# A delta-rule scan in blocks: output pieces summed in PSUM, keys and values scaled by VectorE

## The chip, the cores and the metric

One Trainium2 chip, all 8 of its cores. Each core runs the same program on its own inputs, without messages to the others. The metric is the device time of the slowest core in microseconds, from the first instruction to the last. Each core has five engines with queues of their own that work in order: TensorE (PE in the rows; its weight loads are PEld), VectorE (DVE), ScalarE (ACT), GpSimd (POOL) and SyncE (SP), which issues transfers. They wait for each other by semaphores alone.

## What is computed

One layer: half a feed-forward block with looked-up weights, an attention block, and half a feed-forward block again. The change is in the attention block, in its scan over time. For each of 16 heads (N = 16, D = 128):

```python
def step(S, inp):
    q_t, k_t, v_t, a_t, b_t = inp
    sk = jnp.einsum('ndq,nq->nd', S, k_t)
    err = sk - v_t
    S = S * a_t[:, :, None] - (b_t[:, None] * err)[:, :, None] * k_t[:, None, :]
    o_t = jnp.einsum('ndq,nq->nd', S, q_t)
    return (S, o_t)
S0 = jnp.zeros((N, DV, DQ), dtype=q.dtype)
_, o = lax.scan(step, S0, xs)
```

`k_t`, `v_t`, `q_t` come from projections with a short convolution, `a_t` and `b_t` (beta) from sigmoids. Afterwards the output is normalised, gated and projected. There are 4 sequences of 512 tokens; two cores share one, each puts out 256 tokens.

## The kernel before

The function `scan` lies between the projections and `out_ffn`, from about 470 to 1061 us of the profiled execution. It takes 512 tokens in 16 *supers* of 32 (`SUP`), each of 4 blocks of 8 tokens (`NB`, `BLK`), and the 16 heads in two groups (`GR`). Only the last 8 supers, 8 to 15, put out tokens (`is_q`, `nq` counts them): they carry queries beside the keys, so they do more. A core with the first half of a sequence has zeros in supers 0 to 7.

Within a super `c` the blocks come one after the other, for both groups in turn. VectorE solves a block: `begin` (L1339 to L1343) adds what came before, `mult`, `total`, `lower` and `finish` (L1355 to L1387) solve the 8 x 8 triangle and write W, the weighted result. TensorE turns W (`turn_w`, L1155), ScalarE copies it to SBUF, and TensorE applies it to the later blocks (`cross`, L1111, with ScalarE's mask, then `correct`, L1162). The next block's `begin` waits for that. At the end of a super `correct_super` (L1175) hands over to the next one, `update` (L1191) makes the new state, and `add_update` (L1433) adds it on VectorE.

TensorE's program goes through 8 steps p in a super, two per block (p = 2 j + g). In steps 3 and 5 it also issues `z_start` of the next super (L1138), in steps 1 and 3 `cross_super` (L1123), in 4 and 5 it turns the next super's keys (`k_tiles`). `stay_busy` (L1197) issues multiplications of a constant tile that nobody reads; tables (`FILLS`, `FILLQ`, `FILL_CROSSED`) give their number for each step.

GpSimd prepares the following super in each iteration c, in this order: `o_mult(c - 1)` (L1051, the pieces of the output of the super before, times the solved values; eight of them), `decays(c + 1)` (L992, L996, and at its end the values times beta, L999), `solve_rows(c + 1)` (up to L1030), `state_decay` (L1060), `q_pairs(c + 1)` (L1038), and `keys(c + 2)` (L886: keys times beta into `kbq`, which TensorE multiplies in `cross` and `z_start`). Then VectorE adds the eight pieces of a super's output to `o` (`o_add`, L1425), spread over the blocks 1 and 2 of the next super.

SP issues the transfers, in order: for each c the load of c + 1 (L893 to L907: keys, decays a, beta b and, in query supers, q; it waits for all that read the buffers' former content), the Gram pieces (L915), the values (L924), a small round trip through memory (L942, L946) and `load_queries(c + 1)` (L929, 2 MB, which waits for `o_step`, counted by `o_add`). The load of a super c whose super c - 2 has queries waits, in L902, for `z_mm`, counted by `z_start`:

```python
if is_q(c - 2):
    for g in range(GR):
        sp.wait_ge(z_mm[g], c - 1)
```

At the start VectorE clears all tiles (`cleared`), which TensorE, ScalarE and GpSimd wait for, and GpSimd then makes decays, rows and keys of super 0.

The order on VectorE is written out by hand: in a block, `begin(c,0,j)`, products of group 0, slots `(j, "first", 2)` and `(j, "first", 4)`, `begin(c,1,j)`, the rest of both groups, with slots of `"second"`. `spare(c)` puts further work into these slots.

Of the kernel before, what the change touches and what calls it, by code (L numbers as in the profile page):

```python
# [734 lines left out]
def scan(nc, k_d, v_d, a_d, q_d, b_d, gk_d, gq_d, o, al_d):  # L735
# [4 lines left out]
    with ExitStack() as ctx:  # L740
# [50 lines left out]
        consts, cleared = sem("consts"), sem("cleared")  # L791
        CONSTS, CLEARED = 8, 13
# [11 lines left out]
        om_done, o_step = sem("om_done"), sem("o_step")  # L804
# [5 lines left out]
        def nq(c):  # L810

            return max(0, c - QSUP)
# [52 lines left out]
        FILLS, FILLQ = (4, 0, 6, 0, 5, 4, 2, 5), (3, 0, 5, 0, 4, 4, 2, 5)  # L865
# [9 lines left out]
        def keys(eng, c):  # L875

            u = c % 2
            eng.wait_ge(in_done[u], loads(c))

            if c >= 2:  # L880
                eng.wait_ge(x_mm, x_no(c - 2, XS - 1) + 1)
                if c >= 3:
                    eng.wait_ge(x_mm, xf_no(c - 3, GR - 1) + 1)
                for g in range(GR):
                    after(eng, z_mm[g], c - 2)
            eng.tensor_tensor(kbq[u][:, 0, :, :], k[u][:, :, :], b[u][:, 1, :, :], ALU.mult).then_inc(kb_done, 1)  # L886

        @block.sync
        def _(sp):
# [36 lines left out]
            def load_queries(c):  # L926
                u = c % 2
                after(sp, o_step, BLK * nq(c - 1))
                sp.dma_start(Gq[u][:, :, :, :, :], gq_d[c - QSUP:c - QSUP + 1].broadcast_to([P, NB, BLK, N, BLK])).then_inc(gq_in[u], 16)  # L929
# [21 lines left out]
        def _(pool):  # L951
# [18 lines left out]
            pool.wait_ge(cleared, CLEARED)  # L970

            def decays(c):
                u = c % 2
                if c >= 2:

                    for g in range(GR):
                        pool.wait_ge(wf_done[g], WFS * (c - 1))
                        pool.wait_ge(zf[g], NB * (c - 1))
                        if is_q(c - 2):
                            pool.wait_ge(os_done[g], NB * nq(c - 1))  # L980
                    pool.wait_ge(t_mm, al_no(c - 2) + 1)
                after(pool, de_done, c)
                after(pool, f_done, c)
                after(pool, n_step, 12 * (c - 1) + 6)
                after(pool, dq_done, PAIRS * nq(c))
                pool.wait_ge(in_done[u], loads(c))
                n = DP * c
                for s in range(BLK, 0, -1):
                    av = blocks(a[u][:, :, :])[:, :, :, s - 1:s]
                    after(pool, dp_step, n if s < BLK else 0)  # L990
                    dst = Dp[:, :, :, s - 2, s:] if s > 1 else D0[u][:, :, :, 1:]
                    pool.tensor_tensor(dst, Dp[:, :, :, s - 1, s:], av.broadcast_to([P, NB, N, BLK + 1 - s]), ALU.mult).then_inc(dp_step, 1)  # L992
                    n += 1
                for j in range(NB - 1, -1, -1):
                    pool.wait_ge(dp_step, n)
                    pool.tensor_tensor(suf[u][:, j, :], suf[u][:, j + 1, :], D0[u][:, j, :, BLK], ALU.mult).then_inc(dp_step, 1)  # L996
                    n += 1
                pool.wait_ge(v_in[u], 16 * (c // 2 + 1))
                pool.tensor_tensor(r[u][:, :, :], r[u][:, :, :], b[u][:, 0, :, :], ALU.mult).then_inc(r_done, 1)  # L999

            def solve_rows(c):

                u = c % 2
                pool.wait_ge(g_in, 16 * NB * (c + 1))
                pool.wait_ge(dp_step, DP * (c + 1))
                if c >= 2:
                    for g in range(GR):
                        pool.wait_ge(chain[g], CHAIN * (c - 1))
                n = 12 * c
                dec = Dp[:, :, :, :, :].rearrange("p j n s t -> p (j n) s t")  # L1010
                gram = Gr[:, :, :, :, :].rearrange("p t j n s -> p t (j n) s")
                for h in range(2):
                    kn = KN[u][:, h, :, :, :, :].rearrange("p j n t s -> p (j n) t s")
                    for t in range(1, HB):
                        at = HB * h + t
                        pool.tensor_tensor(kn[:, :, t, 0:t], gram[:, at - 1, :, HB * h:at], dec[:, :, HB * h:at, at], ALU.mult).then_inc(n_step, 1)
                pool.tensor_tensor(KF[u][:, :, :, :, :].rearrange("p j n t s -> p (j n) t s"),
                                   gram[:, HB - 1:, :, 0:HB].rearrange("p t n s -> p n t s"),
                                   dec[:, :, 0:HB, HB:BLK].rearrange("p n s t -> p n t s"), ALU.mult).then_inc(f_done, 1)
                f = KN[u][:, :, :, :, :, :].rearrange("p h j n t s -> p (h j n) (t s)")  # L1020
                pool.wait_ge(n_step, n + 6)
                pool.tensor_tensor(pq[:, :, 0:2], f[:, :, 9:15:5], f[:, :, 4:10:5], ALU.mult).then_inc(n_step, 1)
                pool.tensor_tensor(pq[:, :, 2:3], f[:, :, 14:15], f[:, :, 8:9], ALU.mult).then_inc(n_step, 1)
                pool.wait_ge(n_step, n + 8)
                pool.tensor_tensor(f[:, :, 8:14:5], f[:, :, 8:14:5], pq[:, :, 0:2], ALU.add).then_inc(n_step, 1)
                pool.tensor_tensor(f[:, :, 12:13], f[:, :, 12:13], pq[:, :, 2:3], ALU.add).then_inc(n_step, 1)
                pool.wait_ge(n_step, n + 10)
                pool.tensor_tensor(pq[:, :, 2:3], f[:, :, 13:14], f[:, :, 4:5], ALU.mult).then_inc(n_step, 1)
                pool.wait_ge(n_step, n + 11)
                pool.tensor_tensor(f[:, :, 12:13], f[:, :, 12:13], pq[:, :, 2:3], ALU.add).then_inc(n_step, 1)  # L1030
# [9 lines left out]
            def o_mult(c):  # L1040
# [4 lines left out]
                for lo, hi in ((0, NB),) if c < LAST else ((0, NB - 1), (NB - 1, NB)):  # L1045
                    for g in range(GR):
                        pool.wait_ge(r_out[g], NB * nq(c) + hi)
                    for s in range(BLK):
                        f = Gq[u][:, lo:hi, s, :, s:]
                        e = blocks(r[u][:, :, :])[:, lo:hi, :, s:s + 1]  # L1050
                        ins = pool.tensor_tensor(f, f, e.broadcast_to([P, hi - lo, N, BLK - s]), ALU.mult)  # L1051
                        if hi == NB:
                            ins.then_inc(om_done, 1)

            def state_decay(c, g):

                pool.wait_ge(al_ld, 16 * (c + 1))
# [3 lines left out]

            decays(0)
            solve_rows(0)
            pool.wait_ge(kb_done, 1)
            keys(pool, 1)
            for c in range(NSUP):
                if c and is_q(c - 1):
                    o_mult(c - 1)
                if c < LAST:
                    decays(c + 1)  # L1070
                    solve_rows(c + 1)
# [5 lines left out]
                if c + 2 < NSUP:  # L1077
                    keys(pool, c + 2)
# [3 lines left out]
        def _(pe):  # L1082
# [44 lines left out]
            def z_start(c, g):  # L1127
# [3 lines left out]
                pe.wait_ge(in_done[u], loads(c))  # L1131
                for i in range(GR):
                    after(pe, s_sum[i], SUMS * (c - 1))
# [59 lines left out]

            def stay_busy(n):
# [5 lines left out]
            pe.wait_ge(cleared, CLEARED)  # L1200
# [6 lines left out]
            for c in range(NSUP):  # L1207
                more = c < LAST
                for p in range(XALL if more else XS):
# [19 lines left out]
                    if more and p in (4, 5):  # L1229
                        k_tiles(c + 1, p - 4)  # L1230
                    stay_busy(FILL_CROSSED.get(p, 0))
                    if more and p in (1, 3):
                        cross_super(c, p // 2)
                    stay_busy((FILLQ if is_q(c) else FILLS)[p])

        @block.scalar
        def _(act):
# [51 lines left out]
            act.wait_ge(cleared, CLEARED)  # L1289
# [32 lines left out]
        def _(dve):  # L1322
            def at(c, j):
                return CHAIN * c + CH * j

# [90 lines left out]
            def o_add(c, s):  # L1416

                u = c % 2
                ov = blocks(o[:, nq(c), :, :])[:, :, :, s:]
                if s == 0:  # L1420
                    for g in range(GR):
                        dve.wait_ge(os_done[g], NB * nq(c + 1))
                dve.wait_ge(om_done, BLK * nq(c) + s + 1)
                after(dve, o_step, BLK * nq(c) + s)
                dve.tensor_tensor(ov, ov, Gq[u][:, :, s, :, s:], ALU.add).then_inc(o_step, 1)  # L1425
# [9 lines left out]
            dve.memset(busy[:, :], 1.0).then_inc(cleared, 1)  # L1435
            dve.memset(z0[:, :, :], 0.0).then_inc(cleared, 1)
            dve.memset(Dp[:, :, :, :, :].rearrange("p j n s t -> p (j n) (s t)")[:, :, 1::BLK + 2], 1.0).then_inc(cleared, 1)
            for u in range(2):
                dve.memset(KN[u][:, :, :, :, :, :], 0.0).then_inc(cleared, 1)
                dve.memset(D0[u][:, :, :, 0:1], 1.0).then_inc(cleared, 1)  # L1440
                dve.memset(suf[u][:, :, :], 1.0).then_inc(cleared, 1)
# [362 lines left out]
```

## Time and profile before

| | us |
|---|---|
| time, median of 3 runs (lowest, highest) | 1180.97 (1179.54, 1190.08) |
| the profiled execution's own time | 1188.26 |
| its span, first to last instruction, on the slowest core (core 3) | 1186.2 |
| spans of the 8 cores | 1152.8 to 1186.2 |
| busy: TensorE, VectorE, GpSimd, ScalarE | 995.9, 854.7, 745.5, 557.1 |

TensorE's share of busy time holds the `stay_busy` matmuls, 183.6 us in 593 of them over the whole kernel, so it says little. In a row of a timeline the number in brackets is the time for which the engine sat idle before the instruction, and behind the arrow stands what ended that; `x16` counts instructions of one kind that the timeline puts together. An fp32 matmul stands in the trace as two records.

### The profile page before, as it was taken

Reading aid. Unit: us, or ns where it says so; the run is one execution under the profiler, and the core shown is the slowest. Engines: PE = TensorE matmul, PEld = TensorE weight load, DVE = VectorE, ACT = ScalarE, POOL = GpSimd, SP = SyncE. Lnnn points to the kernel's source line nnn. Section 1 sums busy time; section 2 is a strip of 40 time slices with the busy share of each in tenths; the row PEclk is TensorE's granted clock in tenths of the full one; section 3 lists DMA queues with packets and bytes.
Section 4 is the critical chain, followed back from the end, with each engine's and each line's share of the span. In section 5 each row is a group of like instructions: output and inputs, shape, how many; then the busy total and the mean of one; then the engine's idle time right before and its main releaser. Section 6 shows DMA issues by size and latency. Waiting matters only on the chain. (4 is left out here: it accounts for less than half of the span.)

```text
span 1186.2 us, 16297 instructions; the slowest of 8 cores (1152.8 to 1186.2 us)
## 1 busy us (share of the span) xinstructions
PE 995.9 (84%) x4658; PEld 637.4 (54%) x4658; DVE 854.7 (72%) x2187; ACT 557.1 (47%) x1513; POOL 745.5 (63%) x802
## 2 busy tenths in 40 slices
PE   1577778699999994599999999999888879859998
PEld 1232323268888883155555555556555545526484
DVE  4999999657788885267777777778887887765110
ACT  5988788245556661344444444443443433203010
POOL 6567687334445551788887778878999998731000
PEclk9979787778899998589999999997899988879999
DMA  3432222012838646654444347644355624119100
GB/s 89 159 104 74 95 74 80 33 65 95 244 122 223 187 133 165 177 151 147 144 116 145 124 134 208 197 135 157 117 189 180 214 76 162 72 35 410 75 1 18
DMA packets 117319, 157.93 MB, mean 133 GB/s; under 512 B 5760, under 2 KB 96992, under 8 KB 111856
## 3 DMA queue, kind: packets, MB, share of 16 engines
q1 hardware_dynamic: 115216, 138.55, 37.4%
q10 hardware_dynamic: 2016, 18.35, 4.7%
q8 instruction: 38, 0.62, 0.2%
q14 instruction: 49, 0.40, 0.1%
HBM read 129.97 MB, written 26.92 MB: 132 GB/s over the span
## 5 line engine op out<-in xcount | busy, mean ns | idle before, releaser
L1197 PE MATMUL sc_pW<-sc_busy 128*128 128x512 bf16 x593 | 183.6, 417 | 23.8 <-DVE sc_KN L1445 23.8
L1269 ACT ACTIVATE sc_X<-sc_pX,sc_mask 64x16 f32<-64x16 f32 (+4 forms) x768 | 138.7, 274 | 111.5 <-PE sc_pC L1162 107.8
L245 POOL TENSOR_SCALAR f_lev<-f_m,f_less,f_half_of 128x1024 uint16<-128x1024 int32 (+2 forms) x102 | 144.1, 1457 | 63.6 <-DVE f_m L357 63.6
L546 POOL TENSOR_TENSOR pr_wl<-ab_w,pr_wh 128x512 fp32r<-128x512 f32 x80 | 103.1, 1299 | 110.2 <-ACT pr_wh L618 110.2
L271 PE MATMUL f_pgu<-f_xnT,f_lev 128*128 128x512 f32 (+1 forms) x176 | 95.5, 705 | 40.7 <-DVE f_lev L380 40.7
L723 DVE SCALAR_TENSOR_TENSOR pr_y<-pr_pp,pr_cw,pr_y 128x511 f32<-128x511 f32 (+1 forms) x144 | 95.1, 660 | 39.5 <-ACT pr_y L645 35.8
L593 PE MATMUL pr_pp<-pr_xh,pr_wl 128*128 128x512 f32 (+2 forms) x320 | 118.7, 371 | 0.0
L593 PE MATMUL pr_pp<-pr_xh,pr_wh 128*128 128x512 f32 (+2 forms) x320 | 115.4, 361 | 0.0
L593 PE MATMUL pr_pp<-pr_xl,pr_wh 128*128 128x512 f32 (+2 forms) x320 | 115.4, 361 | 0.0
L1339 DVE TENSOR_TENSOR sc_pC<-sc_pC,sc_D 128x64 f32<-128x64 f32 x126 | 29.1, 231 | 109.2 <-PE sc_pC L1162 86.0
L1197 PEld LDWEIGHTS sc_pW<-sc_busy 128*128 128x128 bf16 x593 | 55.9, 105 | 85.9 <-issue 53.4
L992 POOL TENSOR_TENSOR sc_Dp<-sc_Dp,sc_a 128x64 f32<-128x64 f32 (+6 forms) x112 | 88.7, 792 | 16.7 <-DVE sc_KN L1445 8.7
L1060 POOL TENSOR_TENSOR sc_S<-sc_S,sc_Ab 128x1024 f32<-128x1024 f32 x28 | 66.0, 2362 | 46.7 <-issue 44.2
L320 ACT ACTIVATE f_lev<-f_m,f_half_of,f_less 128x1024 uint16<-128x1024 int32 (+2 forms) x68 | 92.5, 1465 | 0.1
L271 PEld LDWEIGHTS f_pgu<-f_xnT,f_lev 128*128 128x128 f32 (+1 forms) x176 | 38.5, 224 | 97.3 <-issue 59.1
L1111 PE MATMUL sc_pX<-sc_kbq,sc_kx 128*64 128x192 f32 (+2 forms) x288 | 55.5, 305 | 30.4 <-ACT sc_XF L1269 21.8
L1355 DVE TENSOR_TENSOR sc_tmp<-sc_KN,sc_pC 128x128 f32<-128x128 f32 x256 | 71.6, 280 | 11.7 <-POOL sc_KN L1030 9.5
L380 DVE COPY_PREDICATED f_lev<-f_bits,f_lev 128x2048 f32<-128x2048 uint8 (+4 forms) x22 | 73.8, 3353 | 6.9 <-ACT f_bits L289 5.2
L1149 PE MATMUL sc_pC<-sc_zt,sc_ident 128*128 128x128 f32 (+5 forms) x252 | 78.0, 394 | 0.0
L1363 DVE TENSOR_REDUCE sc_pC<-sc_tmp 128x32 f32<-128x128 f32 x256 | 74.2, 290 | 1.8
L593 PEld LDWEIGHTS pr_pp<-pr_xh,pr_wl 128*128 128x128 f32 x320 | 64.2, 201 | 9.0 <-issue 1.0
L593 PEld LDWEIGHTS pr_pp<-pr_xh,pr_wh 128*128 128x128 f32 x320 | 64.1, 200 | 8.2
(198 smaller groups left out, 2366.1 us busy)
## 6 DMA issues: line engine op xcount, KB each, us to landing
sc_Gr<-gk_d SPq DMA_DIRECT2D x64, 448.0 KB, 7.9
ab_w<-in_W ACTq DMA_DIRECT2D x14, 1280.0 KB, 6.1
sc_Gq<-gq_d SPq DMA_DIRECT2D x8, 2048.0 KB, 8.0
sc_Ab<-al_d SPq DMA_DIRECT2D x14, 1024.0 KB, 5.0
sc_b<-b_d SPq DMA_DIRECT2D x16, 512.0 KB, 5.3
f_idx<-in_idx SPq DMA_DIRECT2D x15, 512.0 KB, 4.4
ou_gu<-gu_d SPq DMA_DIRECT2D x1, 5504.0 KB, 33.6
gu_d<-f_lev SPq DMA_DIRECT2D x10, 512.0 KB, 2.9
```

Of the source, the lines that this page charges most:

```text
L245: pool.tensor_scalar(words[:, h::2], m0[u][:, 0:w], less[:, j, h:h + 1], half_of[:, j, 0, h:h + 1], ALU.mult, ALU.add).then_inc(side_done, 1)
L271: last = pe.matmul(bank[0:m, :], weight(o, mat, k), xnT[:, k, :], start=(k == 0), stop=(k == KH - 1))
L320: act.activation(words[:, h::2], m0[u][:, 0:w], ACT.Identity, bias=half_of[:, j, 0, h:h + 1], scale=less[:, j, h:h + 1]).then_inc(cand_don ...
L380: dve.copy_predicated(lev[u][:, 0:c, 0:w], mid(mask_of(p, bit), 1, c), lev[u][:, c:2 * c, 0:w]).then_inc(look, 1)
L546: pool.tensor_tensor(wl[h % 2][:, i, :, :], w[h % 2][:, i, :, :], wh[h % 2][:, i, :, :].bitcast(F32), ALU.subtract)\
L593: last = pe.matmul(pp[n % RP][:, 0:hi - lo], p, q, start=(j == 0), stop=(j == len(passes) - 1))
L723: ins = dve.scalar_tensor_tensor(yt[:, j:wdt], p[:, 0:wdt - j], cw[:, h, i, K - 1 - j:K - j], yt[:, j:wdt], ALU.mult, ALU.add)
L992: pool.tensor_tensor(dst, Dp[:, :, :, s - 1, s:], av.broadcast_to([P, NB, N, BLK + 1 - s]), ALU.mult).then_inc(dp_step, 1)
L1149: pe.matmul(new, ident[:, :], zt[g][:, 0:new.shape[1], :, SUP - new.shape[3]:], start=True, stop=False)
L1197: pe.matmul(pW[:, :], busy[:, 0:P], busy[:, :], start=True, stop=True)
L1269: ins = act.activation(dst[..., n, :], src[..., n, :], ACT.Copy, scale=mask_[:, n:n + 1])
L1363: dve.tensor_reduce(dst, tmp[g][:, :, :, :], mybir.AxisListType.X, ALU.add).then_inc(chain[g], 1)
```

## The change

It has five parts, all in `scan`.

1. The setup's clearing is divided. VectorE clears `Dp`, `suf` 0 and `busy`; GpSimd the rest. VectorE, not GpSimd, makes keys, values, decays and rows of super 0 and the keys of super 1. TensorE starts on `busy`, ScalarE without any of them.
2. `keys(c + 2)` moves from the end of GpSimd's iteration c to the end of super c on VectorE, behind `finish(c,1,3)` and ahead of `begin(c+1,0,0)`.
3. `values(c + 1)`, so far the end of `decays`, moves to VectorE, ahead of `begin(c,0,3)`.
4. The eight `o_add` of a super go. TensorE sums the pieces of super c - 1 in step 3 of super c by eight multiplications with the identity, into the bank `pT`, behind `z_start(c+1,0)` and ahead of `cross_super(c,1)`; they take the place of two `stay_busy` matmuls there, and the table has three fewer in steps 2 and 4. VectorE adds the sum once, in slot (2, "first", 2). `load_queries` waits for the sum (`o_mm`) instead of the additions, `k_tiles` waits until VectorE has read it.
5. At the end of the last super VectorE multiplies the last block's pieces, and TensorE sums blocks 0 to 2 and block 3 in two banks.

```diff
-        FILLS, FILLQ = (4, 0, 6, 0, 5, 4, 2, 5), (3, 0, 5, 0, 4, 4, 2, 5)
+        FILLS, FILLQ = (4, 0, 6, 0, 5, 4, 2, 5), (3, 0, 4, 0, 2, 4, 2, 5)
...
             def load_queries(c):
                 u = c % 2
-                after(sp, o_step, BLK * nq(c - 1))
+                after(sp, o_mm, nq(c - 1))
...
             for c in range(NSUP):
                 if c and is_q(c - 1):
                     o_mult(c - 1)
...
                     q_pairs(c + 1)
-                if c + 2 < NSUP:
-                    keys(pool, c + 2)
...
+            def o_sum(c, lo, hi, bank, done):
+
+                u = c % 2
+                for s in range(BLK):
+                    pe.wait_ge(*done(s))
+                    last = pe.matmul(bank[:, :].rearrange("p (j n t) -> p j n t", j=NB, t=BLK)[:, lo:hi, :, s:], ident[:, :],
+                                     Gq[u][:, lo:hi, s, :, s:], start=(s == 0), stop=(s == BLK - 1))
+                last.then_inc(o_mm, 1)
+
+            def o_sum_all(c):
+
+                pe.wait_ge(t_out, al_no(c + 1) + (c + 1 < LAST))
+                after(pe, o_step, nq(c))
+                o_sum(c, 0, NB, pT, lambda s: (om_done, BLK * nq(c) + s + 1))
...
                     if more and p in (3, 5):
                         z_start(c + 1, p // 4)
                     if more and p in (4, 5):
+                        if c and is_q(c - 1):
+                            pe.wait_ge(o_step, nq(c))
                         k_tiles(c + 1, p - 4)
-                    stay_busy(FILL_CROSSED.get(p, 0))
+                    if p == 3 and c and is_q(c - 1):
+                        o_sum_all(c - 1)
+                    else:
+                        stay_busy(FILL_CROSSED.get(p, 0))
                     if more and p in (1, 3):
                         cross_super(c, p // 2)
...
+            def values(c):
+
+                u = c % 2
+                dve.wait_ge(in_done[u], loads(c))
+                dve.wait_ge(v_in[u], 16 * (c // 2 + 1))
+                dve.tensor_tensor(r[u][:, :, :], r[u][:, :, :], b[u][:, 0, :, :], ALU.mult).then_inc(r_done, 1)
...
             keys(dve, 0)
+            values(0)
+            dve.wait_ge(dec_set, 2)
+            decays(dve, 0)
+            dve.wait_ge(cleared, KN_SET[0])
+            solve_rows(dve, 0)
+            dve.wait_ge(cleared, D0_SET)
+            keys(dve, 1)
...
+                put(more, (3, "first", 0), values, c + 1)
...
-                for i in range(BLK):
-                    put(c > 0 and is_q(c - 1), (1 + i // 4, "second", 1 + i % 4), o_add, c - 1, i)
+                put(c > 0 and is_q(c - 1), (2, "first", 2), o_add, c - 1, 0, NB, pT)
...
+                if c + 2 < NSUP:
+                    keys(dve, c + 2)
+            last_block()
+            o_add(LAST, 0, NB - 1, pT)
+            o_add(LAST, NB - 1, NB, pU)
```

## Rows read from the trace of the kernel before

**Rows 1.** stretches, core 3: us, busy (instructions) PE, PEld, DVE, ACT, POOL; PEclk, DMA, GB/s

```profile
900.00:938.00 38.00, 32.44 (x191) 19.98 (x190) 30.30 (x118) 15.35 (x69) 36.90 (x45) 1.00 0.55 173
```

**Rows 2.** timeline of core 3, VectorE's begin: start, duration, operation [idle before <-releaser]

```profile
791.55 0.23 DVE L1339 TENSOR_TENSOR sc_pC<-sc_pC,sc_D 128x64 f32<-128x64 f32 x1 [1.10 <-PE sc_pC L1162]
...
901.59 0.23 DVE L1339 TENSOR_TENSOR sc_pC<-sc_pC,sc_D 128x64 f32<-128x64 f32 x1 [0.50 <-PE sc_pC L1175]
...
939.85 0.23 DVE L1339 TENSOR_TENSOR sc_pC<-sc_pC,sc_D 128x64 f32<-128x64 f32 x1 [0.51 <-PE sc_pC L1175]
...
996.80 0.23 DVE L1339 TENSOR_TENSOR sc_pC<-sc_pC,sc_D 128x64 f32<-128x64 f32 x1 [1.09 <-PE sc_pC L1162]
```

**Rows 3.** timeline of core 3, GpSimd and TensorE in block 0 of super 13

```profile
948.04 1.26 POOL L886 TENSOR_TENSOR sc_kbq<-sc_k,sc_b 128x512 f32<-128x512 f32 x1
...
949.40 0.67 PE L1111 MATMUL sc_pX<-sc_kbq,sc_kx 128*64 128x192 f32 x3 [1.44 <-issue]
```

**Rows 4.** waits of SP's queue, core 3, 700 to 1020: us in total, times, longest

```profile
SPq L902 <- PE sc_pZ L1138: 31.6, 6, 6.4
```

**Rows 5.** timeline of core 3, the load of super 14: TensorE, SP, ScalarE

```profile
934.10 2.00 PE L1138 MATMUL sc_pZ<-sc_kbq,sc_S 128*128 128x64 f32 x16
...
936.20 0.32 SPq L904 DMA_DIRECT2D sc_k<-k_d  x1
...
945.34 0.63 ACT L1264 ACTIVATE sc_kx<-sc_k 128x512 f32<-128x512 f32 x1 [2.62 <-DMA sc_kbq<-q_d]
```

**Rows 6.** timeline of core 3, VectorE in super 8

```profile
751.34 0.23 DVE L1339 TENSOR_TENSOR sc_pC<-sc_pC,sc_D 128x64 f32<-128x64 f32 x1 [1.39 <-PE sc_pC L1175]
...
756.75 0.23 DVE L1339 TENSOR_TENSOR sc_pC<-sc_pC,sc_D 128x64 f32<-128x64 f32 x1 [1.02 <-PE sc_pC L1162]
...
765.63 0.23 DVE L1339 TENSOR_TENSOR sc_pC<-sc_pC,sc_D 128x64 f32<-128x64 f32 x1 [1.11 <-PE sc_pC L1162]
...
768.57 0.23 DVE L1339 TENSOR_TENSOR sc_pC<-sc_pC,sc_D 128x64 f32<-128x64 f32 x1 [1.39 <-PE sc_pC L1162]
...
770.73 0.21 DVE L1385 TENSOR_TENSOR sc_W<-sc_DE,sc_pC 128x64 f32<-128x64 f32 x1
...
773.91 0.23 DVE L1339 TENSOR_TENSOR sc_pC<-sc_pC,sc_D 128x64 f32<-128x64 f32 x1 [1.76 <-PE sc_pC L1162]
...
782.33 0.23 DVE L1339 TENSOR_TENSOR sc_pC<-sc_pC,sc_D 128x64 f32<-128x64 f32 x1
```

**Rows 7.** timeline of core 3, TensorE and SP in super 8

```profile
768.46 2.00 PE L1138 MATMUL sc_pZ<-sc_kbq,sc_S 128*128 128x64 f32 x16
...
771.62 0.27 PE L1155 MATMUL sc_pW<-sc_ident,sc_W 128*64 128x128 f32 x1
...
778.42 0.32 SPq L904 DMA_DIRECT2D sc_k<-k_d  x1
```

**Rows 8.** VectorE lines L1425, L886: times, ns min/median/max, first and last start

```profile
L1425 DVE TENSOR_TENSOR o<-o,sc_Gq x64: 276/654/4635, 798.3 to 1060.7; 128x512 f32<-128x512 f32 x8, 128x448 f32<-128x448 f32 x8, 128x384 f32<-128x384 f32 x8, 128x320 f32<-128x320 f32 x8
...
L886 DVE TENSOR_TENSOR sc_kbq<-sc_k,sc_b x1: 691/691/691, 481.4 to 481.4; 128x512 f32<-128x512 f32 x1
```

**Rows 9.** timeline of core 3, TensorE: an fp32 matmul and what follows

```profile
744.66 1.02 PE L1149 MATMUL sc_pC<-sc_zt,sc_ident 128*128 128x512 f32 x2
...
745.52 0.38 PE L1197 MATMUL sc_pW<-sc_busy 128*128 128x512 bf16 x1
```

**Rows 10.** start of scan: VectorE's timeline; a group: busy, mean | idle before

```profile
501.70 0.29 DVE L1355 TENSOR_TENSOR sc_tmp<-sc_KN,sc_pC 128x128 f32<-128x128 f32 x1 [9.54 <-POOL sc_KN L1030]
...
L992 POOL TENSOR_TENSOR sc_Dp<-sc_Dp,sc_a 128x64 f32<-128x64 f32 (+6 forms) x112 | 88.7, 792 | 16.7 <-DVE sc_KN L1445 8.7
```

**Rows 11.** timeline of core 3, VectorE's last additions

```profile
1056.44 4.55 DVE L1425 TENSOR_TENSOR o<-o,sc_Gq 128x512 f32<-128x512 f32 x8 [0.77 <-POOL sc_Gq L1051]
```

**Rows 12.** TensorE after an idle time: timeline; stretches, columns as above

```profile
1018.94 0.30 PE L1155 MATMUL sc_pW<-sc_ident,sc_W 128*64 128x128 f32 x1 [2.95 <-DVE sc_W L1385]
...
1019.00:1026.00 7.00, 7.00 (x30) 5.60 (x31) 6.07 (x28) 2.04 (x10) 0.19 (x1) 0.52 0.75 301
```

## What the change will do to the time

> **What bounds the kernel now.** I took the table of stretches first, to see which engine is full where. In a stretch that is nearly super 12, GpSimd is busy 36.90 of 38.00 us, TensorE 32.44 and VectorE 30.30 [rows 1]. GpSimd looks like the bound. The timeline of VectorE's `begin` then gives the period. Super 12 to super 13 is 939.85 - 901.59 = 38.26 us. From super 9 to super 14, at `begin(c,0,1)`, it is (996.80 - 791.55)/5 = 41.05 us on average, so some supers are longer than the clean one [rows 2].
>
> What does GpSimd's fullness cost others? The timeline of the handover shows `keys` ending GpSimd's iteration at 948.04 + 1.26 us, and TensorE's first cross matmul behind it at 949.40 after 1.44 us of idleness [rows 3]. So one short wait per super is GpSimd's. The rest of a super is a relay between VectorE (solve) and TensorE (correct): nearly every `begin` waits for `correct` [rows 2, 6].
>
> The waits of SP's queue show the row that decides: the load of super c+2 is held for `z_start` in TensorE's step 5, six times, in supers 8 to 13 [rows 4]. The handover shows how late that is: `z_start` runs 934.10 to 936.10, the load is issued at 936.20, and ScalarE, which waits for all four of its transfers, goes on at 945.34 [rows 5]. That is 9.1 us after the issue, and 5.5 us after VectorE has begun the next super (939.85).
>
> **The change part by part.** All sums are against the profiled execution (1188.3 us, span 1186.2); it is 7.3 above the median of the runs, 1180.97.
>
> *Keys move to VectorE, at the end of super c.* The multiplication itself is 0.69 us there, beside 1.26 on GpSimd [rows 3, 8]. But it needs the load of c+2, and VectorE's queue is in order: behind it stand `begin(c+1,0,0)` and the whole next super. On GpSimd the same wait ended behind other work. In supers 8 to 13 the end of the super becomes: `begin(c,0,3)` to load issue, 778.42 - 773.91 = 4.5 us [rows 6, 7], less about 0.5 for the two busy matmuls dropped at step 4: 4.0; landing 9.1; keys 0.7. Sum 13.8, where super 8 took 782.33 - 773.91 = 8.4 [rows 6]. VectorE stands still some 5 us. In return TensorE's 1.44 us wait goes [rows 3], and so does `begin(c,1,0)`'s wait, 1.39 [rows 6], since TensorE catches up meanwhile. I count 1.4 for both, because they lie on one path. Supers 0 to 7 don't have the late load: the 0.69 at the super's end lies before `begin(c,1,0)`, which waits 1.39 anyway. Nothing to 0.69 x 7; with `values` I take +1 (0 to +5).
>
> *Values move to VectorE* ahead of `begin(c,0,3)`, which waits 1.76 us for TensorE [rows 6]; 0.69 hides there. Without that cover it costs 0.69 a super; that is the +5 above.
>
> *GpSimd* loses the 1.26 of keys [rows 3] and a multiplication of the same size for values in each super. It is no longer what ends a wait, so this gives nothing beyond the 1.4.
>
> *The output sum.* Eight additions on VectorE (median 0.654 us, up to 4.635 [rows 8]) go. TensorE gets eight fp32 matmuls of 64 x (8+7+...+1) = 2304 columns. A 512-column one takes 0.86 us from start to next start, 1.02 alone [rows 9]: 2304/512 x 0.86 = 3.9 us (4.6 by 1.02). They stand in TensorE's step 3, behind `z_start`; VectorE takes the sum at the middle of the first half of block 2, ahead of `begin(c,1,2)`. From super 8: `begin(0,2)` 765.63 to `z_start` 768.46 is 2.8 us [rows 6, 7]; `z_start` 2.0; the sum 3.9; the addition 0.7; VectorE's rest up to W, 770.73 - 768.57 and 0.4 around it, 2.6 [rows 6]; then TensorE's turn of W to `begin(0,3)`, 773.91 - 771.62 = 2.3, or 1.4 if ScalarE's piece is ready sooner: 1.8 [rows 6, 7]. Block 2 takes 13.8 us (13.4 to 14.9), where it took 8.3 plus the additions.
>
> The cells written in PSUM are runs of 8, 7, ... 1 columns. No row shows such a write. Its price lies between 0.86 us per 512 columns [rows 9] and the slowest fp32 rate in these rows, `z_start`'s 2.00 us for 8 heads of 64 columns with a weight load each [rows 7], which would make 9.0 us of the sum. I take the lower, since the weights stay the same and only the runs are new. The Trainium skill says the contrary: "Advanced Engine Details and Errata", section "PSUM Cachelines", holds that any non-contiguous pattern slows matmuls significantly. By that the time would be nearer to rival (c); no row of this trace shows it.
>
> *New cycle*, `begin(c,0,0)` to the next: block 0 as in super 9's 791.55 - 782.33 = 9.2, less 1.4: 7.8 [rows 2, 6]; block 1 765.63 - 756.75 = 8.9 [rows 6]; block 2 13.8; end 13.8: 44.3 us. Against 41.05 that is +3.25.
>
> *Setup.* VectorE's first solve waits 9.54 us for GpSimd's KN, and GpSimd had itself waited 8.7 for VectorE's memsets [rows 10]. Now VectorE makes decays and rows of super 0 itself behind fewer memsets: between 0 and -9.5, I take -6, since the 8.7 goes but its own multiplications come in.
>
> *Tail.* The last additions are 4.55 us from 1056.44 [rows 11]; now VectorE multiplies a quarter, TensorE sums some 576 columns (1 us), one short addition: -2 (0 to -3).
>
> *Clock.* Where TensorE had idled 2.95 us for VectorE's W (block 2 of super 14), the next 7 us ran at a granted 0.52 [rows 12], its lower level of 1.2 GHz; `z_start` there would take twice its 2.0. The new cycle has two such idle stretches per super, in block 2 and at the keys. Part of what TensorE then does slower is behind VectorE: 0 to 2.8 a super, I take 1.4 x 5 = +7.
>
> *Sum:* setup -6; early supers +1; start of super 9 9.1 + 0.7 against 782.33 - 778.42, less 1.4: +4.5; five cycles 5 x 3.25 = +16.3; rest of super 14 (8.9 + 13.8 + 8.4 against 41.05 - 9.2) -0.8; super 15, with the sum but without `z_start`, +2 (-1 to +4); tail -2: +15.0; clock +7: +22. 1188.3 + 22 = 1210.3; less 7.3, on the median: **1203**.
>
> **The rivals.** (a) *Faster: the load is no obstacle.* If the transfers landed by 4.4 us after the issue (778.42 + 4.4 is VectorE's end of super 8), keys would find them, and the cycle would be 7.8 + 8.9 + 13.8 + 8.4 + 0.7 = 39.6, or, with the sum half hidden too, about 36.5, above GpSimd's 36.9 - 2.5. Six cycles of -1.5 to -4.5, setup -6 and tail -2: 1147 to 1165. For it speaks GpSimd's full stretch [rows 1]; against it the 9.1 [rows 5]. It decides at that landing time.
> (b) *No change: the sum costs less.* If TensorE, with fewer busy matmuls, reaches the sum 2.5 us earlier, the cycle is 41.8; setup -6, early supers +1, super 9 +4.5, cycles 5 x 0.75 = +3.8, rest of super 14 -3.3, super 15 0, tail -2: -2, and the clock stays: 1179. For it speaks that the order in which TensorE comes to step 3 depends on VectorE, which now also lacks the additions of block 1.
> (c) *The PSUM runs* bring the sum to the slow bound, 9.0 us: +5.1 in the seven supers 9 to 15, 36 us: 1239.
> (d) *Keys held up beside GpSimd.* The two-input addition took up to 4.635 us [rows 8] beside GpSimd, and keys has two inputs of the same size: at worst 4.635 - 0.69 = 3.9, six times, 24 us: 1227. The Trainium skill ("SBUF — State Buffer", section "Who interferes with whom") has VectorE instructions with two SBUF inputs contend with GpSimd reading; the 276 to 4635 ns of one line agree. Keys moves off GpSimd, but onto such a form.
>
> **How the numbers follow.** Forecast 0.53 (its own range 1188 to 1224, from the bounds of clock, setup and sum), (b) 0.21, (a) 0.15, (c) 0.05, (d) 0.06. About one per cent, 12 us, is what a measurement tells from no change. Faster by more: (a) and a sliver of (b), 0.17. Within it: the rest of (b) and the forecast's low end, 0.23. Slower: 0.60. The range reaches from (b)'s low end, 1172, to (d) and a little more, 1231; (a) and (c), 0.20 together, are left out.
>
> **What would show it.** In the profile after, `keys` on VectorE with an idle time of 4 to 6 us before it, released by the load, six times; an idle time of 6 to 7 us before the addition in block 2, released by TensorE; a period near 44 us; fewer waits of VectorE at the setup; more low-clock stretches. If keys shows no idle time before it, the forecast is wrong at its main term. If the period in supers 9 to 13 is under 40, (a) holds; if the sum's eight matmuls span 7 us or more at full clock, (c).

## The result: slower by 4.3 per cent, more than twice the forecast loss

The changed kernel takes 1235.65 us in the median (1233.16 to 1239.19) beside 1184.46 for the kernel before in the same job: a ratio of 1.043, 95% interval 1.035 to 1.052, so 51 us. A second measurement beside later runs gave 1.047 (1.033 to 1.062). Ratios and intervals leave out the executions in which the cores of one die showed a lower granted clock and took longer, so a ratio need not be that of the two medians. The forecast was +22 on the profiled execution, 1203, range to 1231: the sign and the place were right, the size was not.

The profiled execution's span is 1231.4 us on core 7, now the slowest; VectorE is busy 837.5 us (854.7 before), GpSimd 690.4 (745.5), TensorE 1024.4 (995.9). Less busy time on two engines and more time in all points to waits. VectorE's groups by line, for the scan of core 7 (busy time, mean ns of one | idle time before), show both waits that were forecast:

```profile
L887 DVE TENSOR_TENSOR sc_kbq<-sc_k,sc_b 128x512 f32<-128x512 f32 x15 | 15.1, 1006 | 45.3 <-DMA sc_kbq<-q_d 45.3
...
L1470 DVE TENSOR_TENSOR o<-o,sc_pT 128x512 f32<-128x512 f32 (+1 forms) x8 | 5.4, 671 | 55.9 <-PE sc_pT L1212 55.9
```

VectorE idles 45.3 us before `keys` (six waits of 6.8 to 8.4, and one of 1.7 at the end of super 6) and 55.9 before the additions of the sum (six waits of 7.8, and 9.1 in super 15). Super 12 on VectorE, from its `begin(12,0,0)` to the next one (these answer to [rows 2] and [rows 6]):

```profile
923.70 0.22 DVE L1387 TENSOR_TENSOR sc_pC<-sc_pC,sc_D 128x64 f32<-128x64 f32 x1
...
926.11 0.22 DVE L1387 TENSOR_TENSOR sc_pC<-sc_pC,sc_D 128x64 f32<-128x64 f32 x1
...
933.15 0.23 DVE L1387 TENSOR_TENSOR sc_pC<-sc_pC,sc_D 128x64 f32<-128x64 f32 x1 [2.38 <-PE sc_pC L1175]
...
942.03 0.23 DVE L1387 TENSOR_TENSOR sc_pC<-sc_pC,sc_D 128x64 f32<-128x64 f32 x1 [1.12 <-PE sc_pC L1175]
...
951.05 0.69 DVE L1470 TENSOR_TENSOR o<-o,sc_pT 128x512 f32<-128x512 f32 x1 [7.81 <-PE sc_pT L1212]
...
954.01 0.21 DVE L1433 TENSOR_TENSOR sc_W<-sc_DE,sc_pC 128x64 f32<-128x64 f32 x1
...
956.39 0.23 DVE L1387 TENSOR_TENSOR sc_pC<-sc_pC,sc_D 128x64 f32<-128x64 f32 x1 [0.36 <-PE sc_pC L1175]
...
971.53 1.05 DVE L887 TENSOR_TENSOR sc_kbq<-sc_k,sc_b 128x512 f32<-128x512 f32 x1 [6.81 <-DMA sc_kbq<-q_d]
...
972.50 0.22 DVE L1387 TENSOR_TENSOR sc_pC<-sc_pC,sc_D 128x64 f32<-128x64 f32 x1
```

Blocks 0, 1 and 2 begin at 923.70, 933.15 and 942.03, block 3 at 956.39, and the next super at 972.50: 48.8 us, where [rows 2] have 38.26 for the same super on core 3 of the kernel before. The addition has waited 7.81 us, `keys` 6.81. The other engines in the same super, to set beside [rows 5] and [rows 7]:

```profile
926.24 0.37 PE L1204 MATMUL sc_pU<-sc_wF,sc_kS 32*128 32x128 f32 x1 [2.43 <-DVE sc_S L1489]
...
944.84 2.00 PE L1151 MATMUL sc_pZ<-sc_kbq,sc_S 128*128 128x64 f32 x16
...
946.68 4.24 PE L1212 MATMUL sc_pT<-sc_Gq,sc_ident 128*128 128x512 f32 x16
...
954.27 0.30 PE L1168 MATMUL sc_pW<-sc_ident,sc_W 128*64 128x128 f32 x1 [2.46 <-DVE sc_W L1433]
...
959.74 3.67 PE L1151 MATMUL sc_pZ<-sc_kbq,sc_S 128*128 128x64 f32 x16
...
963.51 0.32 SPq L962 DMA_DIRECT2D sc_k<-k_d  x1
...
963.55 2.35 POOL L1071 TENSOR_TENSOR sc_S<-sc_S,sc_Ab 128x1024 f32<-128x1024 f32 x1 [13.96 <-issue]
```

The sum takes 4.24 us behind `z_start`. TensorE then sits idle 2.46 us until VectorE has written W, as forecast. What comes after that is the surprise: the second `z_start` takes 3.67 us where the first took 2.00. The table of stretches (columns of [rows 1], granted clock third from the end) says why:

```profile
942.03:954.00 11.97, 9.64 (x53) 6.75 (x51) 4.09 (x20) 4.30 (x21) 7.32 (x8) 1.00 0.20 83
...
954.00:966.00 12.00, 11.73 (x47) 8.91 (x48) 8.23 (x37) 3.94 (x20) 2.45 (x2) 0.52 0.34 120
```

From 942 to 954 the granted clock is 1.00, from 954 to 966 it is 0.52, the level of 1.2 GHz. Over supers 9 to 13 of all cores the second `z_start` is that slow 31 times in 40; in the kernel before it is so 9 times. The load, held for that slow `z_start`, goes out at 963.51. GpSimd's `state_decay`, which by the code waits for the same `z_start`, comes at 963.55 after 13.96 us of idleness: the engine that was full [rows 1] now waits.

Averages over supers 9 to 13, worked out from the starts of `begin`, of the load's issue and of `keys` (us, mean of all 8 cores, here and for the periods and blocks of the runs below; the period is one super; "end" is the load's issue to the start of keys, or to the super's end where GpSimd makes them; "keys" is their start to the next super):

| | block 0 | block 1 | block 2 | block 3 to load | end | keys | period |
|---|---|---|---|---|---|---|---|
| forecast | 7.8 | 8.9 | 13.8 | 4.0 | 9.1 | 0.7 | 44.3 |
| changed kernel | 10.1 | 8.9 | 14.1 | 6.6 | 8.8 | 1.1 | 49.6 |
| kernel before | 10.6 | 11.6 | 9.7 | 4.5 | 4.0 | | 40.4 |

### The profile page after: what moved, and what is told of

The parts are those of the page before. It is cut to its first block and busy times, and to the rows that moved or that the text cites. A ratio compares the mean times of both kernels' runs of the same rounds, so it can differ in the third digit from the quotient of the medians.

```text
span 1231.4 us, 16418 instructions; the slowest of 8 cores (1209.1 to 1231.4 us)
## 1 busy us (share of the span) xinstructions
PE 1024.4 (83%) x4764; PEld 659.0 (54%) x4764; DVE 837.5 (68%) x2186; ACT 557.2 (45%) x1513; POOL 690.4 (56%) x748
## 3 DMA queue, kind: packets, MB, share of 16 engines
q1 hardware_dynamic: 115216, 138.55, 37.1%
## 5 line engine op out<-in xcount | busy, mean ns | idle before, releaser
L1233 PE MATMUL sc_pW<-sc_busy 128*128 128x512 bf16 x555 | 181.0, 434 | 15.5 <-POOL sc_mask_t L1025 15.5
L271 PE MATMUL f_pgu<-f_xnT,f_lev 128*128 128x512 f32 (+1 forms) x176 | 90.5, 674 | 44.3 <-DVE f_lev L380 44.3
L593 PE MATMUL pr_pp<-pr_xh,pr_wl 128*128 128x512 f32 (+2 forms) x320 | 114.3, 357 | 0.0
L593 PE MATMUL pr_pp<-pr_xh,pr_wh 128*128 128x512 f32 (+2 forms) x320 | 111.1, 347 | 0.0
L593 PE MATMUL pr_pp<-pr_xl,pr_wh 128*128 128x512 f32 (+2 forms) x320 | 111.0, 347 | 0.0
L909 POOL TENSOR_TENSOR sc_Dp<-sc_Dp,sc_a 128x64 f32<-128x64 f32 (+6 forms) x105 | 82.1, 781 | 30.7 <-DVE sc_pq L936 11.8
L1233 PEld LDWEIGHTS sc_pW<-sc_busy 128*128 128x128 bf16 x555 | 53.4, 108 | 77.4 <-issue 33.6
L1347 ACT ACTIVATE sc_wS<-sc_pW 64x128 f32<-64x128 f32 x96 | 25.8, 268 | 126.0 <-PE sc_pW L1168 125.9
L1162 PE MATMUL sc_pC<-sc_zt,sc_ident 128*128 128x128 f32 (+5 forms) x252 | 81.6, 409 | 0.0
L1151 PE MATMUL sc_pZ<-sc_kbq,sc_S 128*128 128x64 f32 (+1 forms) x480 | 69.6, 307 | 0.0
```

The source lines that it names most:

```text
L271: last = pe.matmul(bank[0:m, :], weight(o, mat, k), xnT[:, k, :], start=(k == 0), stop=(k == KH - 1))
L593: last = pe.matmul(pp[n % RP][:, 0:hi - lo], p, q, start=(j == 0), stop=(j == len(passes) - 1))
L909: eng.tensor_tensor(dst, Dp[:, :, :, s - 1, s:], av.broadcast_to([P, NB, N, BLK + 1 - s]), ALU.mult).then_inc(dp_step, 1)
L1162: pe.matmul(new, ident[:, :], zt[g][:, 0:new.shape[1], :, SUP - new.shape[3]:], start=True, stop=False)
L1233: pe.matmul(pW[:, :], busy[:, 0:P], busy[:, :], start=True, stop=True)
```

## The experiments

The theory was that VectorE's two waits (for the late load, and for the sum) add up, and that TensorE, idle behind each, loses clock. Its rivals: the sum alone, or the keys' wait alone, makes the loss; or the clock costs nothing, since VectorE is the one that is late. In the expectations the theory is S, the sum alone O, the keys' wait alone K.

**1. Keys back on GpSimd,** the rest as in the changed kernel.

```diff
                 if c < LAST and is_q(c + 1):
                     q_pairs(c + 1)
+                if c + 2 < NSUP:
+                    if c == 0:
+                        pool.wait_ge(kb_done, 2)
+                    keys(pool, c + 2)
...
-                if c + 2 < NSUP:
-                    keys(dve, c + 2)
```

> The changed kernel with one part undone: keys(c+2) is made by GpSimd at the end of its iteration again. Theory S (two stalls of VectorE, keys 7.0 us and sum 7.8 us a super, each idling TensorE so that stretches after it run at the lower clock): the keys' stall goes, 8 us less in each of six supers, and the slow first block with it, 1.6 more; TensorE's wait for keys, 1.4, returns: about -50, 1180 to 1195. Theory O (the sum in TensorE alone makes the loss; ScalarE and TensorE wait for the same load anyway, so the keys' wait only shows it at another engine): no change, 1225 to 1240. Theory K (the keys' stall alone makes the loss): 1170 or below, since the shorter setup stays.

Measured 1206.83, ratio 1.0175 (1.007 to 1.028); the period falls from 49.6 to 43.8. So the keys' stall is worth 5.8 us a super here, and "the sum alone" falls; so does "the keys' wait alone", as 1.7 per cent of loss stays. The time is above the 1180 to 1195 expected.

**2. Eight additions on VectorE again,** TensorE's sum only for the last super, and the busy matmuls and the wait of `load_queries` as before the change.

```diff
...
-                put(c > 0 and is_q(c - 1), (2, "first", 2), o_add, c - 1, 0, NB, pT)
+                for i in range(BLK):
+                    put(c > 0 and is_q(c - 1), (1 + i // 4, "second", 1 + i % 4), o_add8, c - 1, i)
...
```

> The changed kernel with another part undone: eight additions per super on VectorE in blocks 1 and 2 as before, no sum on TensorE except for the last super, the busy matmuls of before in those steps. Theory S: the wait of 7.8 us, the addition and TensorE's idle time behind it go, some 5 us of additions and the slow clock of the keys' stall stay: 3 to 7 us less in each of seven supers, 1190 to 1215. Theory O: 1172 to 1185. Theory K: 1225 to 1240.

1221.48, ratio 1.031 (1.020 to 1.042): a smaller gain than expected. Block 2 falls to 9.2 us, but block 1 rises to 11.5 with its share of the additions. The end rises from 8.8 to 11.6: `load_queries`, which waits for the additions again, goes out later, the load follows it by 4.5 us in place of 11.7, and lands later. The period is 47.5, so the sum's net cost beside what it replaced is some 2 us a super, the later landing counted in.

**3. The load without its wait for `z_start`,** with keys still on VectorE.

```diff
-                    if is_q(c - 2):
-                        for g in range(GR):
-                            sp.wait_ge(z_mm[g], c - 1)
```

> The changed kernel with one wait less in SP's queue: the load of super c+2 no longer waits for the z_start of super c+1 (step 5); the wait for cross_super of super c (step 3) stays, so the load can go some 12 us earlier. Theory S: all four transfers land before VectorE comes to keys, the stall of 7.0 us falls to under 1, and the low clock of the next first block goes: about 8 us in each of six supers, 1180 to 1195. Theory O: no change, 1225 to 1240. A rival to both, that the load then collides with the 2 MB of load_queries issued at the same time, and GpSimd's q_pairs and the output pieces come late instead: 1210 or above with a new wait for om_done.

1208.42, ratio 1.019 (1.011 to 1.027), like experiment 1 and again above the 1180 to 1195 expected. The period is 44.1. The idle time before `keys`, in all six supers, falls from a mean of 39.6 us to 6.1, and is 1.1 on core 3, the slowest of this run. With keys on VectorE and the load issued earlier most of the stall is gone: it was the load's time, not the multiplication, that cost. A wait for GpSimd's products did not appear. As a control, **the same line taken out of the kernel before**:

> The kernel before with the same wait taken out of SP's queue, as a control: keys stay on GpSimd, whose wait for the load was 7.3 us over four supers there. If the late load costs only where it stands in VectorE's queue: ratio 0.99 to 1.005. If the load's lateness holds the kernel before too: 0.98 or less; then the gain of the earlier load says nothing about the move of keys.

1185.91, ratio 0.997 (0.992 to 1.002): no change that can be told. In the kernel before, where the wait for it does not stand in VectorE's queue, the lateness costs nothing that can be told.

**4. Fillers in TensorE's idle times.**

```diff
+                    if p == 7 and is_q(c) and c + 2 < NSUP:
+                        stay_busy(10)
                     for u in updates(c, p):
...
+                    if p == 3 and c and is_q(c - 1):
+                        stay_busy(10)
```

> The changed kernel with ten more busy matmuls (about 2.2 us) at each of the two places where TensorE sits idle: behind cross_super in step 3 of supers 9 to 15, and ahead of the updates in step 7 of supers 8 to 13. VectorE's two stalls stay. If the low clock after the idle times is a cost of its own (by the trace after: block 0 at 9.4 instead of 7.8 us, block 3 to the load at 7.1 instead of 4.0, some 5 us a super): the granted clock of these stretches rises to 1.0 and the time falls by 20 to 30, 1205 to 1215. If the clock costs nothing because VectorE is the one that is late: no change, 1230 to 1240; if the fillers only stand in the way: slower.

The stretches that answer to those of the changed kernel, on core 5 of this run:

```profile
892.89:905.00 12.11, 11.80 (x63) 7.65 (x62) 4.23 (x22) 4.31 (x21) 7.83 (x8) 1.00 0.21 84
...
905.00:917.00 12.00, 11.23 (x76) 7.99 (x77) 9.78 (x36) 5.39 (x22) 5.79 (x5) 1.00 0.60 193
```

and the second `z_start` there:

```profile
909.08 2.00 PE L1151 MATMUL sc_pZ<-sc_kbq,sc_S 128*128 128x64 f32 x16
```

The clock stays at 1.00, `z_start` is back at 2.00, "block 3 to load" falls from 6.6 to 4.2 and block 0 from 10.1 to 9.2; block 2 (13.9) and the end (9.2) hardly move. The period is 46.5: the clock took some 3 us of the changed kernel's 49.6. In time the run is less clear: 1244.17 in the median, 1217.95 to 1289.19, ratio 1.031 (1.016 to 1.047) from two of its four executions. So a second form was run, with **the fillers of step 3 alone**, beside the changed kernel again:

> The changed kernel itself, beside the next two: ratio to the kernel before 1.035 to 1.052, as its first measurement.

> The changed kernel with ten more busy matmuls in step 3 alone, behind cross_super, where TensorE idled 2.5 us until VectorE's W; nothing is added at the keys' stall. Both stalls stay. The low clock from there to the next super is the largest part of what the forecast left out (block 3 to the load at 7.1 instead of 4.0 us). If the low clock is a cost of its own: the period falls from 49.5 to 46 or 47 and the ratio to 1.015 to 1.03, beside 1.035 to 1.052 of the changed kernel in the same job. If VectorE alone sets the period: no change.

1235.55 and 1.042 (1.031 to 1.053) beside 1250.37 and 1.047 (1.033 to 1.062). "Block 3 to load" falls to 4.25, as with both fillers. But block 0 is 10.8, 0.4 more than in the changed kernel of the same job, and the end 9.7; the period is 48.6 beside 50.3, where 46 or 47 was expected. What the clock costs is shown in the stretches; that the whole kernel gains by it is not, as the two intervals overlap.

**5. The addition in the second half of block 2,** so that W is written first.

```diff
-                put(c > 0 and is_q(c - 1), (2, "first", 2), o_add, c - 1, 0, NB, pT)
+                put(c > 0 and is_q(c - 1), (2, "second", 0), o_add, c - 1, 0, NB, pT)
```

> The changed kernel with the one addition of the sum moved from the first half of block 2 to its second half, slot (2, second, 0), so that VectorE has written W of block 2, group 0, before it waits for TensorE's sum. The sum itself, its 4.2 us and its place in TensorE's queue stay. If what the sum costs is the wait on VectorE and the idle time that it gives TensorE (2.5 us, then the low clock), the wait falls from 7.8 to about 5, TensorE's idle time behind cross_super goes, and the period of supers 9 to 14 falls from 49.5 to about 44 to 46: ratio to the kernel before 1.005 to 1.025. If it is the 4.2 us that TensorE spends, nothing changes: 1.04.

1219.82, ratio 1.034 (1.028 to 1.040); the period is 46.7 against the 44 to 46 expected. The wait falls from 7.8 to 3.4 us, block 2 from 14.1 to 11.9, "block 3 to load" to 4.5 as TensorE no longer idles. Block 0 at 10.6 and the end at 9.8 take some back. Block 2 is still 3.6 us longer than super 8's 8.28 [rows 6]: that is the sum in one piece on TensorE's path, which experiment 8 takes away.

**6. Both eased** (3 and 5 together).

> Both stalls eased at once: the load of super c+2 without its wait for z_start, and the addition in the second half of block 2. Theory S (the two stalls add up, with the low clock behind each): period 37 to 40, where the kernel before has 38 to 42; with the setup's gain of some 12 us the ratio is 0.975 to 1.0. A rival, that GpSimd is then the bound again or that the transfers collide: 1.0 to 1.02.

1185.83, ratio 0.997 (0.992 to 1.002): the loss is gone, but the period is 42.8 (39.6 to 45.6 by core), above the 37 to 40 expected. Rows of core 2, the slowest, show why: SP's issues, the 2 MB of `load_queries` and then the load of keys, and VectorE's `keys` that needs it (core 2):

```profile
784.14 0.32 SPq L984 DMA_DIRECT2D sc_Gq<-gq_d  x1
...
785.16 0.32 SPq L959 DMA_DIRECT2D sc_k<-k_d  x1
...
803.90 0.92 DVE L887 TENSOR_TENSOR sc_kbq<-sc_k,sc_b 128x512 f32<-128x512 f32 x1 [8.28 <-DMA sc_kbq<-q_d]
```

The load is issued 1.0 us behind the 2 MB and is there only 18.7 us later (13.8 in the mean of supers 9 to 13 and all cores). Issued early, it has the larger transfer ahead of it.

**7. The load ahead of `load_queries`** in SP's queue, added to 6.

```diff
+            load(1)
             for c in range(NSUP):
                 if c < LAST:
-                    load(c + 1)
                     load_grams(c + 1)
...
+                if c + 2 < NSUP:
+                    load(c + 2)
                 if c < LAST and is_q(c + 1):
                     load_queries(c + 1)
```

> The run with both stalls eased (no wait for z_start before the load, the addition in the second half of block 2), and in SP's queue the load of super c+2 ahead of the 2 MB of load_queries instead of behind it. In the run without this order the load was issued 1.0 us behind load_queries and landed up to 20 us after its issue, keys still waiting 25.7 us in all. If the 2 MB ahead of it are the cause: keys wait under 1 us each, all periods 38 to 39, ratio to the kernel before 0.975 to 0.99. If the lateness comes from elsewhere (the eight cores loading at once): waits of 3 to 8 us stay, 0.995 to 1.0.

The waits before `keys`, in all six supers, fall from a mean of 16.7 us to 1.7. On the slowest cores of the two runs they were 25.7 and now 5.0 (core 0; the group starts one super earlier):

```profile
L887 DVE TENSOR_TENSOR sc_kbq<-sc_k,sc_b 128x512 f32<-128x512 f32 x7 | 8.0, 1148 | 5.0 <-DMA sc_kbq<-q_d 5.0
```

The period is 39.1. The median, 1175.84, is 9.5 below the kernel before's in that job, but one execution of four was at 1269.72, and there is no interval.

**8. The sum in three portions,** added to 7: pieces 0 and 1 in step 1, 2 and 3 in step 2, in place of busy matmuls, 4 to 7 in step 3 ahead of `z_start`.

```diff
+                    if summing and p == 3:
+                        o_sum_part(c - 1, 4, BLK)
                     if more and p in (3, 5):
                         z_start(c + 1, p // 4)
...
+                    if summing and p == 1:
+                        o_sum_part(c - 1, 0, 2)
...
+                    if summing and p == 2:
+                        o_sum_part(c - 1, 2, 4)
```

> The same as the run before it, and TensorE's sum in three portions, in steps 1 and 2 in place of busy matmuls and in step 3 ahead of z_start: the addition finds it done. If the sum's 4.2 us in one piece on TensorE's path is what is left of the loss (block 2 at 12.4 us instead of 8.3): periods 35 to 37, ratio 0.955 to 0.975. If the pieces wait for GpSimd's products (om_done) in step 1 and hold TensorE up there: 38 to 40 and no gain over the run before it.

1156.86, ratio 0.977 (0.973 to 0.981). Block 2 is 9.5 us, the period 37.1, and the addition finds its sum done: no idle time before it in supers 9 to 15.

**9. The same sum and late addition, keys on GpSimd,** loads as in the changed kernel:

> Keys back on GpSimd, loads and their order as in the changed kernel, the sum in three portions and the addition late. If keys on VectorE has no use of its own once the sum is out of the way: the same as the run before it, or better, 0.955 to 0.975. If TensorE's wait for keys (1.4 us a super) and GpSimd's fullness come back as the bound: periods 38, 0.98 to 0.99.

1153.55, ratio 0.974 (0.971 to 0.978), the lowest of all, though its interval overlaps that of experiment 8; the period is 36.6. TensorE's portions on core 0, VectorE's addition, and the stretch of one period:

```profile
922.24 1.88 PE L1216 MATMUL sc_pT<-sc_Gq,sc_ident 128*128 128x512 f32 x4
...
927.65 1.45 PE L1216 MATMUL sc_pT<-sc_Gq,sc_ident 128*128 128x384 f32 x4
...
930.79 1.49 PE L1216 MATMUL sc_pT<-sc_Gq,sc_ident 128*128 128x256 f32 x8
```

```profile
933.48 0.68 DVE L1482 TENSOR_TENSOR o<-o,sc_pT 128x512 f32<-128x512 f32 x1
```

```profile
899.00:935.00 36.00, 33.19 (x189) 21.38 (x193) 29.10 (x113) 15.00 (x69) 34.49 (x44) 1.00 0.62 184
```

The portions take 1.88, 1.45 and 1.49 us, the addition starts without a wait, the clock is 1.00. GpSimd is busy 34.49 of 36.00 us here, and it has become the bound. On five of the eight cores it settles at a period of 36.2 with 1.23 us of idle time, the same in each super, and the relay of VectorE and TensorE runs at the same 36.2. TensorE's weight load for the first cross matmuls then starts 0.08 us behind the end of `keys` (core 4):

```profile
940.65 1.26 POOL L887 TENSOR_TENSOR sc_kbq<-sc_k,sc_b 128x512 f32<-128x512 f32 x1
...
941.99 0.52 PEld L1126 LDWEIGHTS sc_pX<-sc_kbq,sc_kx 128*64 128x64 f32 x4 [0.65 <-issue]
```

**10. The same sum, keys on VectorE behind the late load,** to price the keys' stall alone.

> The changed kernel with the sum in three portions and the addition late, loads and queue order unchanged, so that keys(c+2) on VectorE waits for the late load as in the changed kernel. Beside the run that has the same sum and keys on GpSimd (ratio 0.974) it prices the keys' stall alone. Full-clock sum: 6 to 7 us a super in six supers, with the low clock up to 9: 40 to 55 us more than that run, ratio 1.01 to 1.02.

1197.40, ratio 1.012 (1.002 to 1.022). Against experiment 9 that is 44 us more (1197.40 - 1153.55), or 3.7 per cent of the kernel before: the period is 44.9 against 36.6, 8.3 us in each super for a multiplication of 0.7.

**11. Setup, values and tail alone;** keys on GpSimd and eight additions as before.

> Only the setup, values(c+1) and the tail as in the changed kernel; keys(c+2) on GpSimd and the eight additions per super on VectorE as before. If these parts bring what the trace after shows (super 9 begins some 8 to 9 us earlier than before, although super 8 is 6 us longer): 12 to 15 us less than the kernel before, ratio 0.985 to 0.995. If moving values costs what the contention beside GpSimd makes of it (1.4 us instead of 0.7 a super): 0.995 to 1.005.

1189.30 (1180.62 to 1200.90) beside 1184.55: no gain that can be told, and there is no interval. The traces of the two main kernels tell more. VectorE's first memset of the scan, and its `begin` of super 1, in the kernel before (core 3):

```profile
471.16 0.48 DVE L1435 MEMSET sc_busy<- 128x512 bf16 x1 [9.86 <-PEq L425]
...
530.80 0.23 DVE L1339 TENSOR_TENSOR sc_pC<-sc_pC,sc_D 128x64 f32<-128x64 f32 x1
```

and in the changed kernel (core 3), with two of its waits between:

```profile
454.68 0.48 DVE L1491 MEMSET sc_Dp<- 128x512 f32 x1 [11.05 <-PEq L425]
...
461.79 0.69 DVE L887 TENSOR_TENSOR sc_kbq<-sc_k,sc_b 128x512 f32<-128x512 f32 x1 [6.00 <-DMA sc_b<-b_d]
...
470.87 1.87 DVE L930 TENSOR_TENSOR sc_KN<-sc_Gr,sc_Dp 128x64 f32<-128x64 f32 x6 [2.12 <-DMA sc_Gr<-gk_d]
...
511.42 0.23 DVE L1387 TENSOR_TENSOR sc_pC<-sc_pC,sc_D 128x64 f32<-128x64 f32 x1
```

59.64 us became 56.74 (60.1 and 56.6 in the mean of the eight cores). Up to the first `keys` the memsets had taken 10.2 us; most of them went, but now VectorE waits 6.00 us for beta and 2.12 for the Gram pieces, loads whose landing the memsets had covered.

## Why the prediction was right or wrong

**Keys: right in its place, low in its price.** The wait was forecast as "some 5 us" and "4 to 6"; it is 6.8 to 8.4 on core 7, and 6.6 in the mean of all cores. The landing was forecast well (9.1, measured 8.8); the load goes out later than forecast, for the reason below. And "keys 0.7" is 1.1 beside GpSimd, up to 1.61 on core 7: rival (d) in small, 0.4 a super or some 2.6 us in six, not 24. (The addition of 4.635 us that (d) goes by had 128x256 elements, not the 128x512 of keys.)

**The output sum: right.** Block 2 was forecast at 13.8 (13.4 to 14.9) and takes 14.1; the wait, "6 to 7", is 7.8, a little more. Rival (c), runs in PSUM at the slow bound of 9.0 us, fell: 2304 columns took 4.24, or 0.94 us per 512 beside the 0.86 of [rows 9]. By the Trainium skill ("Advanced Engine Details and Errata", section "PSUM Cachelines") any non-contiguous pattern slows matmuls significantly. This case's trace shows some 10 per cent, 0.94 beside 0.86.

**The step that failed: the clock, and what block 0 was to save.** The clock was put at "0 to 2.8 a super, I take 1.4", on the ground that part of TensorE's slowness lies behind VectorE. It does not: after the addition TensorE is the late one, and `z_start`, which the load waits for, lies wholly in the slow stretch. "Block 3 to load" at 4.0 was right at full clock (4.2 in experiment 4) and is 6.6. With both fillers the period falls by 3.0, so by the traces the clock cost some twice the 1.4: 2.3 of it there and 0.9 in block 0.

Block 0, "7.8, as super 9's less 1.4", fails at full clock too: 9.2 in experiment 4, and 10.1 in the changed kernel. The wait before `begin(c,1,0)` did go (at 926.11 VectorE came without one). But TensorE, in order, held its next work behind an update that needs VectorE's addition to the state: it is idle 2.43 us at 926.24, and then VectorE waits 2.38 us at 933.15. In the means, the wait before `begin(c,1,0)` falls from 1.7 us to none and the one before `begin(c,0,1)` rises from 2.1 to 3.4. So block 0 saves 0.4 (10.6 to 10.1), not 1.4; and 9.2, super 9's on core 3, was a low base, as the mean before is 10.6.

Together that makes 49.6 - 44.3 = 5.3 a cycle; five cycles are 26 us, of which 7 were in the sum as clock. In the profiled executions the span grew by 49.5 us in the mean of the eight cores. Supers 9 to 13 hold 45.9 of that, where the forecast had 16.3 and 7; super 8 adds 4.9 (forecast 4.5), super 14 5.1 (forecast -0.8). The scan began 6.6 us earlier in the changed kernel's execution, though nothing ahead of it was changed: that hides as much of the loss.

**Setup: mis-sized.** -6 was forecast; -2.9 came on core 3 and -3.4 in the mean, since the loads were next in line. The step "the 8.7 goes" did not ask what the memsets had hidden.

**The rivals.** (a) fell with the load: it landed at 8.8, not 4.4. Its period came once the load and the sum were out of the way: 37.1 in experiment 8, near the 36.5 worked out for it, but in another kernel. (b), a cheaper sum, did not happen in this order of steps; experiment 8 made it (block 2 at 9.5). What the prediction says of GpSimd, one short wait per super, is too little for a clean super: it stood still 1.10 us in the 38.00 of [rows 1], and TensorE came right behind its `keys` [rows 3], as in experiment 9, where GpSimd sets the period.

## What to carry to other kernels

Before work is moved to an engine with an in-order queue, look at when its inputs arrive, not at how long it takes: 0.7 us of keys cost 6 to 8 us in each super (experiments 1 and 10), because they waited for a load that is issued late, and taking away one wait in another queue mended most of it. A stall of one engine in a relay should be priced with the clock that the other loses behind it, in full where the next release lies in the slow stretch. A wait that goes in one place should be counted as gained only if the next step does not wait in its stead. And a sum on TensorE is cheap in the places where it only kept itself busy, and dear in one piece ahead of what others wait for: the same eight matmuls, in portions and with the addition late, made the difference between 1.018 (experiment 1) and 0.974 (experiment 9).

## What the runs showed of the hardware

An idle time of 2.46 us on TensorE was followed by about 12 us at a granted 0.52, and fillers there and at the keys' stall kept that stretch at 1.00 (experiment 4).

The load of 1.3 MB took the longer from issue to landing the closer it followed the 2 MB of `load_queries`. In the mean of all cores and supers 9 to 13 it took 13.8 us at 1.0 us behind (experiment 6), 11.5 at 4.5 behind (experiment 2) and 8.8 at 11.7 behind (the changed kernel); issued ahead of the 2 MB it took 9.5 (experiment 7).

Nothing was changed ahead of the scan, yet over all runs its first memset started at 452 to 463 us on some cores and at 467 to 476 on others. The slowest core's time holds that too, so that a gain of 3 us in the setup can't be told from single runs.
